# Filler matmuls and the output bias of a routed GELU layer moved to other places

### Which function is being tuned?

```python
q = x @ wq + bq
k = x @ wk + bk
v = x @ wv + bv
w = jnp.einsum('bqh,bkh->bqk', q, k) * scale
w = w + mask                       # causal
w = jax.nn.softmax(w, axis=-1)
z = jnp.einsum('bqk,bkh->bqh', w, v)
z = z @ wo + bo
...
logits = xf @ Wg + bg
gates = jax.nn.softmax(logits, axis=-1)
idx = jnp.argmax(gates, axis=-1)
h = jax.nn.gelu(jnp.einsum('th,ehi->tei', xf, W1) + b1, approximate=False)
y = jnp.einsum('tei,eih->teh', h, W2) + b2
out = jnp.take_along_axis(y, idx[:, None, None], axis=1)[:, 0, :]
```

### What was edited?

- The bias `b2` is no longer added by VectorE: a product of a row of ones with the bias row (one partition deep) opens the accumulation of each tile in PSUM, ahead of the wait for the GELU. ScalarE then copies the tile out of PSUM (`output`), after the GELU of the next tile.
- VectorE is left with the weight copies alone in the tile loop.
- The three `keep_busy` products per tile are gone from the tile loop.
- In the attention steps the `keep_busy` products ahead of `scores` (four) and of `weigh` (six, from s = 4 on) are gone, each with the wait for `o_added` ahead of it.
- Ahead of the last two `turn_second` there are eight `keep_busy` products instead of four, and after the logits of step B - 2 there are 24 instead of eight.
- One wait for `rank_taken` after `find_tokens` is gone.

```diff
--- before.py
+++ after.py
@@ -2785,8 +2785,9 @@
 
             def down(t):
                 wait(pe, y_done, t - 1)
+                nc.tensor.matmul(yps[t % 2][:, 0:D], net.ones[0:1, :], ws[t % NW][0:1, B2], start=True, stop=False)
                 pe.wait_ge(h_done, t + 1)
-                nc.tensor.matmul(yps[t % 2][:, 0:D], thT[t % 2][:, :], ws[t % NW][:, W2], start=True, stop=True).then_inc(y_made, 1)
+                nc.tensor.matmul(yps[t % 2][:, 0:D], thT[t % 2][:, :], ws[t % NW][:, W2], start=False, stop=True).then_inc(y_made, 1)
 
             for sem in (x1_turned, qk_ready, v_ready, p_turned, o_ready):
                 pe.sem_inc(sem, 1)
@@ -2796,15 +2797,10 @@
                 if front(s + 3):
                     turn_first(s + 3)
                 if front(s + 2):
-                    pe.wait_ge(o_added, s + 1)
-                    keep_busy(nc, net, ups[:, 0:P], 4)
                     scores(s + 2)
                 if front(s + 3):
                     queries_and_keys(s + 3)
                 if front(s + 1):
-                    if s > 3:
-                        pe.wait_ge(o_added, s + 1)
-                        keep_busy(nc, net, ups[:, 0:P], 6)
                     weigh(s + 1)
                 if here(s - 1) and s < B - 1:
                     if s - 1 == 0:
@@ -2813,7 +2809,7 @@
                 if here(s):
                     if s >= B - 2:
                         pe.wait_ge(v_done, B)
-                        keep_busy(nc, net, idle, 4)
+                        keep_busy(nc, net, idle, 8)
                     turn_second(s)
                 if s == B - 1:
                     rank(s - 1)
@@ -2826,7 +2822,7 @@
                         pe.wait_ge(g_loaded, 32)
                     logits(s)
                 if s == B - 2:
-                    keep_busy(nc, net, idle, 8)
+                    keep_busy(nc, net, idle, 24)
             keep_busy(nc, net, idle, 10)
             sizes()
             rank(B - 1)
@@ -2834,7 +2830,6 @@
             find_tokens()
             pe.wait_ge(o_added, B)
             pe.wait_ge(lg_taken, B)
-            pe.wait_ge(rank_taken, len(GROUPS))
             pe.wait_ge(token_ready, 1)
             keep_busy(nc, net, idle, 20)
             turn(0)
@@ -2846,7 +2841,6 @@
                     down(t - 1)
                 if t + 2 < N:
                     turn(t + 2)
-                keep_busy(nc, net, kps[:, 0:P], 3)
 
         @block.scalar
         def _(act):
@@ -2902,6 +2896,11 @@
                 wait(act, y_made, t - 1)
                 act.wait_ge(h_made, t + 1)
                 nc.scalar.activation(thT[t % 2][:, :], hps[t % 2][:, 0:P], ACT.Gelu, bias=ws[t % NW][:, B1]).then_inc(h_done, 1)
+
+            def output(t):
+                act.wait_ge(y_made, t + 1)
+                wait(act, y_stored[t % NY], 16 * (t // NY))
+                nc.scalar.activation(y[t % NY][:, :], yps[t % 2][:, 0:D], ACT.Copy).then_inc(y_done, 1)
 
             nc.scalar.activation(std[:, :], net.stat[:, :, 1], ACT.Sqrt, bias=net.epst[:, 0:1]).then_inc(std_done, 1)
             for sem in (xc_done, qk_done, v_done, p_done):
@@ -2932,6 +2931,9 @@
                 if t + 1 < N:
                     copy_tokens(t + 1)
                 gelu(t)
+                if t >= 1:
+                    output(t - 1)
+            output(N - 1)
 
         @block.vector
         def _(v):
@@ -3071,14 +3073,7 @@
             def copy_weights(t):
                 e = v.value_load(expert_of[0:1, t:t + 1], min_val=0, max_val=E - 1)
                 wait(v, y_made, t - NW + 1)
-                wait(v, y_done, t - NW + 1)
                 nc.vector.tensor_copy(ws[t % NW][:, :], w[:, bass.ds(e, 1), :].rearrange("p a f -> p (a f)")).then_inc(w_copied, 1)
-
-            def output(t):
-                v.wait_ge(w_copied, t + 1)
-                v.wait_ge(y_made, t + 1)
-                wait(v, y_stored[t % NY], 16 * (t // NY))
-                tt(y[t % NY][:, :], yps[t % 2][:, 0:D], ws[t % NW][:, B2], ALU.add).then_inc(y_done, 1)
 
             v.wait_ge(std_done, 1)
             nc.vector.reciprocal(net.rstd[:, :], std[:, :])
@@ -3131,12 +3126,8 @@
             v.drain()
             nc.vector.tensor_copy(token[:, :], tid[:, :]).then_inc(token_ready, 1)
             name_experts()
-            for t in range(NW - 1):
+            for t in range(N):
                 copy_weights(t)
-            for t in range(N):
-                output(t)
-                if t + NW - 1 < N:
-                    copy_weights(t + NW - 1)
     return ys
```

### What does the profiler show before the change?

One profiled execution on the slowest core, in us unless ns is written; L12 is line 12 of the kernel. 1 busy time (PEld: TensorE's weight loads), 2 busy tenths in 40 slices (PEclk: granted clock), 3 DMA queues, 4 the chain that ended last, 5 costly groups with the idle time before them and its releaser, 6 DMA issues. The chain is left out here.

```text
span 1413.8 us, 23397 instructions
## 1 busy us (share of the span) xinstructions
PE 1237.5 (88%) x7211; PEld 756.4 (54%) x7211; DVE 998.6 (71%) x2862; ACT 751.2 (53%) x1623; POOL 581.6 (41%) x787
## 2 busy tenths in 40 slices
PE   3899999999999899972867999998899987998898
PEld 1233333333333688971444555665678886777533
DVE  7788888888887485647777877544578537686586
ACT  1477677677676403544565665342541333566554
POOL 3533433433422205428744443334221657553066
PEclk7799999999999899995889999899999998899999
DMA  5211111111111442211232332330210331000001
GB/s 153 68 46 47 53 40 47 52 41 47 52 30 43 127 97 51 64 42 31 46 68 44 71 68 61 67 65 1 75 35 24 73 86 57 16 16 1 1 23 38
DMA packets 88463, 73.01 MB, mean 52 GB/s; under 512 B 21155, under 2 KB 75371, under 8 KB 88339
## 3 DMA queue, kind: packets, MB, share of 16 engines
q1 hardware_dynamic: 82687, 61.08, 16.8%
q0 software_dynamic: 4544, 9.32, 2.9%
q10 hardware_dynamic: 1108, 1.11, 0.3%
HBM read 51.60 MB, written 18.37 MB: 49 GB/s over the span
## 5 line engine op out<-in xcount | busy, mean ns | idle before, releaser
L706 DVE TENSOR_REDUCE a_nm<-a_aps 128x1 f32<-128x512 f32 x512 | 330.0, 686 | 68.4 <-PE a_aps L426 68.4
L666 ACT ACTIVATE a_prob<-a_sps 128x512 f32<-128x512 f32 x512 | 269.8, 599 | 116.1 <-PE a_sps L439 115.8
L426 PE MATMUL a_aps<-a_K,a_Q 96*128 96x512 bf16 x512 | 188.9, 394 | 26.5 <-DMA a_K<-k_parts 25.0
L1589 POOL TENSOR_TENSOR p_h<-p_sl,p_t 128x512 f32<-128x512 f32 x72 | 102.4, 1431 | 156.3 <-ACT p_sl L1882 101.0
L439 PE MATMUL a_sps<-a_Q,a_K 99*128 99x512 bf16 x512 | 155.2, 383 | 1.3 <-ACT a_prob L666 1.3
L449 PE MATMUL a_ops<-a_prob,a_Vg 128*32 128x512 f32 x1024 | 136.0, 604 | 0.0
L426 PEld LDWEIGHTS a_aps<-a_K,a_Q 96*128 96x128 bf16 x512 | 50.0, 98 | 148.9 <-DVE a_nm L706 89.4
L104 POOL CAST a_ms<-a_mr 16x128 bf16<-16x128 f32 x32 | 9.0, 281 | 223.5 <-ACT a_mr L623 223.5
L1662 PE MATMUL p_up_a<-x_normT,p1w_w 128*128 128x512 f32 x144 | 78.4, 628 | 14.5 <-ACT p_sl L1882 12.2
L439 PEld LDWEIGHTS a_sps<-a_Q,a_K 99*128 99x128 bf16 x512 | 50.0, 98 | 63.8 <-ACT a_prob L666 34.3
L1882 ACT ACTIVATE p_sl<-p_up_a 128x512 f32<-128x512 f32 x72 | 42.2, 592 | 75.0 <-PE p_up_b L1664 74.8
(11 more groups left out here) (773 smaller groups left out, 2828.2 us busy)
## 6 DMA issues: line engine op xcount, KB each, us to landing
p_G<-gates_by_expert SPq DMA_DIRECT2D x30, 512.0 KB, 8.0
a_Q<-q_parts SPq DMA_DIRECT2D x192, 32.0 KB
a_K<-k_parts SPq DMA_DIRECT2D x31, 96.0 KB
q_parts<-a_partsq SPq DMA_DIRECT2D x7, 384.0 KB, 2.8
k_parts<-a_partsk SPq DMA_DIRECT2D x7, 384.0 KB, 2.8
token_outputs<-m0e_y SPq DMA_DIRECT2D x39, 64.0 KB
chosen_outputs<-c_y SPq DMA_DIRECT2D x39, 64.0 KB
m0w_w<-in_L_ffn_W SPq DMA_DIRECT2D x1, 2048.0 KB, 8.9
```

What stands on the lines that cost most here:

```text
L426: nc.tensor.matmul(aps[n % 3][:, :], Q[0:MAX, head, q * P:(q + 1) * P], K[0:MAX, head, :], start=True, stop=True).then_inc(a_ready, 1)
L666: nc.scalar.activation(prob[u % 2][:, j, q, :], sps[n % 3][:, :], ACT.Exp).then_inc(p_done, 1)
L706: nc.vector.tensor_reduce(nm[u % 2][:, s:s + 1], aps[n % 3][:, :], AX.X, ALU.max, negate=True).then_inc(a_used, 1)
L1589: nc.gpsimd.tensor_tensor(h[c % 2][:, j, :], sl[u % 3][:, :], t[u % 3][:, :], ALU.mult).then_inc(h_done, 1)
```

### How fast was the old version?

| | before |
|---|---|
| median of 3 runs | 1412.78 us (1412.75 to 1417.92) |
| profiled execution, its time | 1415.93 us |
| profiled execution, its span | 1413.8 us |
| granted TensorE clock, mean | 0.942 of 2.4 GHz |
| PE busy / weight load | 1237.5 us (88%) / 756.4 us |
| VectorE (DVE) busy | 998.6 us (71%) |
| ScalarE (ACT) busy | 751.2 us (53%) |
| GpSimd (POOL) busy | 581.6 us (41%) |

### What did the forecast say?

The tile loop was taken to stay bound by GpSimd's gathers, 1.24 us each. Terms of -2.6, -1 and +4.9 made +1.3 us, with something for eight more records: 1414.8 us, between 1408 and 1424.

### Did it help?

The kernel now needs 2.9% more time.

The changed kernel takes 1460.26 us, median of 10 runs (1446.92 to 1463.27), against 1416.55 us (1412.75 to 1421.0) for the kernel before in the same comparison: a ratio of 1.0291, 95% interval 1.0262 to 1.0321. It is slower by 2.9%, some 41 us by this ratio (the two medians lie 43.7 us apart); the prediction was 1414.8 us with no change that matters.

What follows compares the result with a forecast made beforehand.

Steps and rivals of the forecast that it cites:

- The loop's TensorE work: Tile loop: without filler TensorE needs 7 x 0.11 = 0.78 us per tile, under the gathers' 1.24 us, which keep their pace.
- The clock was expected to hold: Tile loop: clock stays 1.00 with about 112 records, since a stretch with 107 records in 20 us had 1.00.
- The way to a slower kernel that the forecast named: Tile loop at half clock: seven records take 1.56 us per tile, 12 us more, 1427 us; slower given 0.17.
- The attention steps were to gain 1 us: Attention steps: VectorE's 1.09 us wait for a transpose behind filler in one late step goes; minus 1 us.
- The longer filler at the end of the attention: Ahead of the last transposes: filler grows from 24 records to 64, delaying ranks, token list and gathers; plus 4.9 us.
- the largest term: End of the attention: the plus 4.9 us for last transposes starting at 1090.9 instead of 1085.99.
- some 0.7: End of the attention: an allowance, given no figure of its own, for eight records ahead of the second-to-last transposes.
- The loop was to give back 2.6 us of lag behind the gathers: End of tile loop: without filler the lag behind the last gather shrinks, 1154.2 instead of 1156.86; minus 2.6 us.
- 3.5 us for the landing: Last gather of the tile loop: its rows used 3.5 us after its start, as for a gather started at 1107.68.
- ScalarE's copy out: Tile loop: VectorE's and ScalarE's changes are off the path, with no term in the sum.

### Why was the prediction wrong?

The forecast was 1414.8 us, within 0.5% of before; measured were 1460.26 against 1416.55 us, a ratio of 1.0291.

**The main cause.** The product that adds the output bias on TensorE is one row deep. With the same bias product made 128 rows deep (identity times the spread bias rows, same result, same number of records) and nothing else changed, the kernel took 1427.07 instead of 1460.26 us, and the tile loop 55.4 us instead of 85.5, at a granted clock of 1.00 instead of 0.50. The one-row product does two things. Its weight load, and that of the product behind it, start only when TensorE has come to them, where full-depth loads run 0.11 us ahead under the matmul in front. And with it in a loop without filler the clock fell to its lower level, 1.2 GHz, 7 us after the first gather, and stayed there. Only together do they cost this much. At full clock, with the stops and without filler, a tile took 1.23 to 1.26 us, which is the gathers' pace; this is read from the first 19 us of the loop in a trace of the same loop whose clock fell later, and that loop took 79.5 us. At half clock seven full-depth records in a row at 0.217 us would make 1.52 us (an estimate from filler at half clock). Both together made 2.08 us per tile.

On weight loads, the Trainium skill, "TensorE: Matmul & The Clock Gate", section "The mechanism", says that TensorE pulls a load ahead of matmuls in flight when it goes to other rows of the array or to the background weight buffer. The trace agrees for the full-depth products (the load starts 0.11 us before its matmul, although it goes to the same rows as the product in front) and shows that the load of the one-row product, and that of the full-depth product behind it, are not pulled ahead.

**Step by step.**

- *The loop's TensorE work was put at seven records times 0.11 us, 0.78 us per tile.* Wrong. It priced the one-row product like a full one, by the spacing of full-depth records. In the changed kernel the pair kept TensorE for 0.72 us at half clock and 0.41 us (1123.01 to 1123.42) at full clock, not 0.22; at full depth it did take 0.22. At full clock this error alone would have cost next to nothing, as the tile's 1.23 us still fit the gathers' pace.
- *The clock was expected to hold, because another stretch had 1.00 with 107 records in 20 us and the new loop would have 112.* This is the step that failed. The clock fell to 0.50 at 7 us into the loop and stayed there. For seven full-depth records it held: with the deep bias product 112 records in 20 us ran at 1.00. The count of records was the wrong measure, as two of the seven had one row each, and the stretch compared lay in another layer and had fourteen records over 512 columns among its 107. The way to a slower kernel that the forecast named, half clock in the loop, was the right one, but its price of 12 us (1427 us) left out the stops, as the step above did; a tile took 2.08 us, not 1.56, and the loop lost 29.9 us.
- *The attention steps were to gain 1 us without their filler.* Wrong in sign. The clock fell to 0.72 and 0.68 between 1030 and 1070 us, and the steps up to the second-to-last transposes took 10.2 us more, 0.9 of them for the longer filler below. The forecast asked only which waits the filler causes, never what clock it holds in this stretch. With this filler put back alone the clock there was 1.00 again, the way to the first gather 9.3 us shorter, and the kernel took 1445.01 us.
- *The longer filler at the end of the attention was to delay all that follows by 4.9 us.* Right in kind and nearly in size, though the sum has a slip: 7.1 us from 1082.95 end at 1090.05, not at 1090.9, so its own rows give 4.1 us. The last two groups of transposes moved from 5.24 to 9.43 us apart (4.2 us), and another 0.9 us stand ahead of the first of them, where the forecast allowed some 0.7. With this filler alone as before, the kernel took 1454.97 us, 5.3 less. It was not the largest term.
- *The loop was to give back 2.6 us of lag behind the gathers.* It did not. With the loop's filler taken out of the kernel before and nothing else, the loop took 55.6 us, as with the filler, and the kernel 1418.93 against 1416.7 us (ratio 1.0013, interval 0.9990 to 1.0036). Its last gather started at 1148.9 us, as before, but its rows were used only 4.2 us later, and the last tiles ran at a fallen clock. The forecast had put 3.5 us for the landing, where the kernel before itself took 4.1 for this last gather, and full clock for the rest. With the deep bias product, where the clock held, the last output started 6.55 us after the last gather, against 7.66 before: 1.1 us less, of which 0.95 went again because the 39 gathers took that much longer.
- *ScalarE's copy out was called off the path.* Right: with the full-depth bias product and the attention's filler both back, and the copy still on ScalarE, the kernel took 1422.6 us (ratio 1.0019, interval 0.9992 to 1.0045). What was left in its trace is the longer filler and 2 us in the loop, whose cause is open.

So the 47.3 us between the two profiled executions are 29.9 in the tile loop (depth of the bias product), 9.3 in the attention steps (clock), 5.1 from the longer filler on the path, and 3.0 spread over the stretches ahead of and behind this layer.

**What stays open.** The runs do not say whether it was the one-row records themselves or the idle array during the exposed weight loads that took the clock. Five full-depth records per tile, without the one-row pair and its stops, had a clock of 0.91 and 0.81 in two windows, up and down; with the pair added it went to 0.50 and stayed. Why the clock fell 7 us into the loop in the changed kernel's trace, but 13 us into it with the attention's filler back and 19 us with the end filler as before, is open too. It bears on the scatter of the changed kernel's runs, 16 us: the shortest (1446.92 us) had a mean clock of 0.919 and the longest (1463.27 us) 0.905, but that the moment of the fall makes this difference is not shown.

### What carries over to other kernels?

A bias added by a product one row deep is not cheap because it is thin: price its weight load and that of the next product as exposed, watch the clock, and if the bias is already spread over the partitions, use the identity at full depth. Before filler matmuls are removed, ask of each stretch what clock it holds without them, not only what they delay; in a loop paced by something else (here the gathers) a lower clock can be free, while in a chain of dependent steps it is paid for (here 9.3 us). Do not carry a clock over from another stretch by the number of TensorE records, unless they are of the same shape.

### What did the runs show of the hardware that was not expected?

- A TensorE that the profile counts busy for 20.00 of 20 us stayed at a granted clock of 0.50 for the rest of the tile loop once the clock had fallen, 78 us. The Trainium skill, "TensorE: Matmul & The Clock Gate", section "What's actually happening", has 2.4 GHz as the state of a busy array; the trace agrees only if busy there means something other than the profile's busy share.
- Seven records per tile, 112 in 20 us, held 1.00 at full depth; with two of them one row deep the same seven sank to 0.50.
- A pair of one-row records took 0.41 us at full clock and 0.72 us at half clock; a full-depth pair 0.22 us at full clock.
